# Node update of a graph network: the two table subtractions from GpSimd to VectorE, and an earlier place for a copy

### What is the reference?

```python
tot = jnp.clip(jax.ops.segment_sum(mj, src, num_segments=N), 1e-08, None)
h = _ln(h + agg / tot[:, None], gn, bn)
...
for i in range(L):                       # L = 4
    Q = _ln(h @ Wq[i], gq[i], bq[i])
    K = _ln(h @ Wk[i], gk[i], bk[i])
    ...                                  # scores, softmax over the edges of a node
    aggi = jax.ops.segment_sum(alpha[:, None] * m, src, num_segments=N)
    z = jnp.concatenate([h, aggi], axis=-1) @ Wu[i]
    z = jnp.where(z > 0, z, 0.01 * z)
    h = _ln(h + z, go[i], bo[i])
```

### Which lines change?

Both subtractions are taken out of GpSimd's list and put into VectorE's: the first behind the variance of the projections, the second behind `finish_nodes`. In ScalarE's list `table_high` stands two places earlier, ahead of `square` and `qk_deviation`. GpSimd keeps the clearing of the sums and the prefilling.

```diff
@@ vector
+                    def table_rest(t):
+                        if tabling:
+                            e.wait_ge(t_high, q0 + t + 1)
+                            e.tensor_tensor(WT[:, tile(t), :], WT[:, tile(t), :], TT[:, 0, tile(t), :], ALU.subtract).then_inc(t_rest, 1)
+
+                    def table_low(t):
+                        if tabling:
+                            e.wait_ge(t_mid, q0 + t + 1)
+                            e.tensor_tensor(TT[:, 2, tile(t), :], WT[:, tile(t), :], TT[:, 1, tile(t), :], ALU.subtract)
+
...
-                    stages([(1, centre), (3, qk_variance), (1, variance), (3, qk_scale), (1, finish_nodes), (-1, average), (3, qk_finish)])
+                    stages([(1, centre), (3, qk_variance), (4, table_rest), (1, variance), (3, qk_scale), (1, finish_nodes), (4, table_low), (-1, average), (3, qk_finish)])
@@ scalar
-                    stages([(1, hundredth), (2, flat_nodes), (0, flat_pairs), (1, square), (3, qk_deviation), (4, table_high), (1, deviation), (2, qk_square),
+                    stages([(1, hundredth), (2, flat_nodes), (0, flat_pairs), (4, table_high), (1, square), (3, qk_deviation), (1, deviation), (2, qk_square),
                             (2, keep_own), (4, table_middle)])
@@ gpsimd
-                    def table_rest(t):
...
-                    def table_low(t):
...
-                    stages([(4, table_rest), (1, clear), (4, table_low)])
+                    stages([(1, clear)])
```

More of the change, by code:

```diff
@@ L1117, in clear @@
                             e.memset(ACC[:, tile(t), :], 0.0)
-                    def table_rest(t):
-                        if tabling:
-                            e.wait_ge(t_high, q0 + t + 1)
-                            e.tensor_tensor(WT[:, tile(t), :], WT[:, tile(t), :], TT[:, 0, tile(t), :], ALU.subtract).then_inc(t_rest, 1)
-                    def table_low(t):
-                        if tabling:
-                            e.wait_ge(t_mid, q0 + t + 1)
-                            e.tensor_tensor(TT[:, 2, tile(t), :], WT[:, tile(t), :], TT[:, 1, tile(t), :], ALU.subtract)
                     if tabling:
```

### Where does the old version spend its time?

One profiled execution on the slowest core, in us unless ns is written; L12 is line 12 of the kernel. 1 busy time (PEld: TensorE's weight loads), 2 busy tenths in 40 slices (PEclk: granted clock), 3 DMA queues, 4 the chain that ended last, 5 costly groups with the idle time before them and its releaser, 6 DMA issues. The chain is left out here.

```text
span 9627.1 us, 316243 instructions
## 1 busy us (share of the span) xinstructions
PE 7870.1 (82%) x153756; PEld 6971.4 (72%) x100934; DVE 6119.4 (64%) x16053; ACT 5561.4 (58%) x16291; POOL 5526.1 (57%) x7877
## 2 busy tenths in 40 slices
PE   5566666666666599999969997999799979997999
PEld 5455555555555488888858886888688868886999
DVE  5554444444544488888878886788688868884111
ACT  0343443444434388888848885888588858883000
POOL 2255555555555455555538885888588848882000
PEclk9766666666666699999979997999799969997999
DMA  9411111111111166676737772677377727773655
GB/s 375 158 37 37 36 38 36 37 37 37 37 37 37 46 222 215 227 229 219 228 116 237 233 235 99 227 233 236 103 237 233 231 97 238 235 234 147 258 237 217
DMA packets 690264, 1541.51 MB, mean 160 GB/s; under 512 B 90636, under 2 KB 394132, under 8 KB 684315
## 3 DMA queue, kind: packets, MB, share of 16 engines
q1 hardware_dynamic: 629373, 1438.50, 43.7%
q0 software_dynamic: 52768, 77.90, 2.6%
q10 hardware_dynamic: 6654, 4.72, 0.2%
HBM read 1101.49 MB, written 419.29 MB: 158 GB/s over the span
## 5 line engine op out<-in xcount | busy, mean ns | idle before, releaser
L870 POOL DMA_INDIRECT edge_records<-rec_space,slot_all x1600 | 1584.8, 991 | 1641.4 <-DVE slot_all L860 1183.5
L1835 ACT ACTIVATE vals<-carry_h,weight 128x49 f32<-128x49 f32 x9604 | 2320.7, 326 | 6.6
L411 PE MATMUL psum<-TT,hd_t 128*128 128x97 bf16 x9604 | 1381.9, 208 | 126.4 <-DMA hs_t<-one_hots 121.6
L405 PE MATMUL psum<-TT,hd_t 128*128 128x97 bf16 x19208 | 1446.1, 208 | 0.0
L411 PEld LDWEIGHTS psum<-TT,hd_t 128*128 128x128 fp8e4 x9604 | 939.5, 98 | 425.4 <-issue 134.7
L809 ACT COPY one_bsT<-psum 49x500 f32<-49x500 f32 x400 | 207.9, 568 | 1765.7 <-remote 1125.9
L1880 POOL TENSOR_TENSOR vals<-vals 128x343 f32<-128x343 f32 x1372 | 1075.0, 784 | 92.9
L1875 POOL TENSOR_TENSOR vals<-vals 128x343 f32<-128x343 f32 x1372 | 1042.1, 760 | 6.2 <-ACT vals L1835 6.2
L405 PE MATMUL psum<-ts,hs_t 128*128 128x49 bf16 x19208 | 922.4, 184 | 0.0
L1740 DVE SCALAR_TENSOR_TENSOR xks<-recs,psum 128x343 f32<-128x343 f32 x1372 | 696.1, 507 | 353.9 <-PE psum L405 345.0
L1712 PE MATMUL psum<-vals,hs 128*128 128x147 bf16 x9604 | 874.0, 234 | 25.3 <-POOL vals L1880 24.5
(11 more groups left out here) (344 smaller groups left out, 19079.9 us busy)
## 6 DMA issues: line engine op xcount, KB each, us to landing
AJ<-adjacency SPq DMA_DIRECT2D x35, 5488.0 KB, 16.7
recs<-attributes SPq DMA_DIRECT2D x196, 686.0 KB, 5.6
hs<-one_hots SPq DMA_DIRECT2D x392, 336.0 KB, 3.1
one_hots<-hots SPq DMA_DIRECT2D x343, 336.0 KB, 4.1
edge_records<-zeros SPq DMA_DIRECT2D x49, 2278.5 KB
recs_g<-edge_records SPq DMA_DIRECT2D x343, 325.5 KB, 5.1
recs<-attributes SPq DMA_DIRECT2D x196, 514.5 KB, 3.6
hd_t<-one_hots SPq DMA_DIRECT2D x196, 448.0 KB, 4.7
```

Of the source, the lines that this page charges most:

```text
L405: return e.add_instruction(mybir.InstMatmult(name=nc.get_next_instruction_name(), engine=mybir.EngineType.PE, ldweights=False, start_tenso ...
L411: e.matmul(out, hot, parts[0], start=True, stop=False)
L870: e.indirect_dma_start(REC[:, :], bass.IndirectOffsetOnAxis(ap=slot_all[:, i % 4, s:s + 1], axis=0), rec_rings[:, (i // 2) % 4, s, i % 2, ...
L1835: last = e.activation(vals[:, c, 0, :], carry_h[:, par(back), c, :], ACT.Copy, scale=weight[:, par(back), c:c + 1])
```

### What were the times without the change?

| | |
|---|---|
| time, median of 3 runs | 9607.16 us (9581.59 to 9618.17) |
| profiled execution, its time and its span | 9628.86 us, 9627.1 us |
| stretch of the fourth node update with tables, 7778 to 7884 us: busy PE, DVE, ACT, POOL | 66.21, 75.81, 43.09, 32.13 us |
| granted TensorE clock in that stretch | 0.52 |
| ScalarE first copy L1101, second copy L1106, median of 28 | 1.027, 1.045 us |
| GpSimd first subtraction L1122, second L1127, median of 28 | 2.117, 1.992 us |
| VectorE `qk_finish` L1039, shortest and median of 28 | 0.850, 0.853 us |
| fourth update: end of the last `qk_finish` to the end of the last GpSimd subtraction | 7875.74 to 7883.39 us |

### What happened to the run time?

Change in run time: +0.36%.

The changed kernel takes 9622.51 us (median of 42 runs) against 9587.05 us for the kernel before (median of 42 runs beside it): ratio 1.0036, 95% interval 1.0026 to 1.0046. That is 34.5 us of 9587 (24.9 to 44.1), on the stated side. The time of 9622.51 us lies inside the stated range of 9620 to 9670, 2.5 us above its lower end.

The account below looks back on a forecast made before the run. The prediction took VectorE as busiest in the table updates, in a ring with ScalarE and TensorE. Step losses less the gains of the sixth step and the end made +10 us an update, +40 us in all: 9647 us, range 9620 to 9670.

Parts of the forecast that it names:

- the stated side: Whole kernel: slower, forecast 9647 us; chances 0.32 slower by over 0.5%, 0.63 within 0.5%, 0.05 faster by over 0.5%.
- Where the time goes: Four node updates that build tables, about 105 us each: net +10 us an update, +40 us in all.
- VectorE's work: Per tile in those updates: 2.5 to 2.8 us removed, twice 1.22 us added, so VectorE's work hardly changes.
- The chain: L1033's end through TensorE, square and second copy to the second subtraction: 5.57 us, VectorE standing about 2.8 us.
- The step: A full table tile step: 4.95 + 1.22 + 5.57 + 1.22 + 1.27, 14.2 us against 11.83, or 2.4 more.
- All steps of the fourth update: Four full steps lose 2.75, 2.4, 2.35, 2.9 us, fifth 2.8; sixth gains about 0.35; end shrinks 7.65 to 4.8.
- The way to the other side: Chain behind L1033 shrinks, VectorE hardly waits, only the end's gain is left: some 4 us an update, 9590 us.
- the first copy, moved up: ScalarE's order in a tile step: keeps the first subtraction from waiting and delays the square harmlessly; no size given.

### Why was the prediction right?

The main cause of the 34.5 us: the second subtraction was put into VectorE's strict order ahead of the division, `qk_finish` and the next tile's centring, while the copy it needs stands in ScalarE's order behind the square of the projections, which waits for TensorE. VectorE stood 2.77 us per full tile step for it (16.9 us in the fourth update, 0 before), and the step grew from 11.83 to 13.93 us. The growth is smaller than the wait because the next tile's centring hung on that copy in the kernel before as well: its input is made by a small scaling on ScalarE behind it. What is new is the 2.36 us from the end of the copy to that centring, with the subtraction, the division and `qk_finish` in it, where it was 0.38 us before.

```profile
7832.18 3.27 PE L979 MATMUL psum<-WQK,node_t 48*128 48x96 f32 x14 [2.34 <-DVE qk L1033]
```

(This is the projection in the kernel before; in the changed kernel it takes 3.27 us too.) With only that copy moved ahead of the square, and VectorE's list and work untouched, the step is 11.32 us, the four updates take 391.4 us in place of 449.2 (5.8 us of that are steps at a higher TensorE clock), and the kernel is faster than before (ratio 0.9983, 0.9970 to 0.9997).

Below, part one of a tile step runs from the start of the centring (L998) to the end of the scaling of the projections from PSUM (L1033), part two from there to the next centring. A hold is the time by which a VectorE instruction took longer while GpSimd subtracted. Point by point:

- Where the time goes. The prediction placed the whole effect in the four node updates with tables, +10 us each, +40 us in all. Measured: +10.85, +8.74, +10.51 and +8.66, in sum +38.8 us; by the medians, ratio 1.0036, 34.5 us. The forecast of 9647 us lies above the 9622.51 measured mainly because it started from 9607.16 us, the median of three runs, where 42 runs gave 9587.05. That the sum came so near to 40 is in part luck: 2.0 us of it are a step of the third update that ran at a higher TensorE clock in the profile before, and the first update, without mixing, lost 4.0 us in its first full step (9.82 to 13.81) where the forecast, made on the fourth update, had 2.75.
- VectorE's work. It was said to stay almost equal, about 2.45 us added per tile against holds of 2.5 to 2.8 us that end. Measured: twice 1.224 us added, and VectorE busy 76.78 us in the fourth update against 75.96. Right. But not all of a hold's end is time saved, and the sum rightly did not take it so: it subtracted only the 1.0 us at L1000 (`centre`), in part one, and let the rest, at the multiplication by the gain (L1035), disappear in part two. With the first subtraction alone on VectorE the latter hold ended as well, and part two stayed 5.88 us.
- The chain. From the end of L1033 over TensorE's projection, its square and the second copy to the start of the second subtraction the sum had 5.57 us; measured 7789.96 - 7784.44 = 5.52. VectorE was to stand about 2.8 us; measured 2.77.
- The step. 14.2 us was forecast, 13.93 measured. The term that was too large is the stretch from division to the next step: 1.22 for the subtraction and 1.27 for division and `qk_finish`, where their starts overlap the previous ends (7792.29 - 7789.96 = 2.33 us in place of 2.49), and 0.1 us less in part one.
- All steps of the fourth update. For the four full ones losses of 2.75, 2.4, 2.35 and 2.9 us were forecast; measured 2.74, 2.10, 1.62 and 2.56. For the fifth 2.8, measured 2.80 (8.23 to 11.03). For the sixth a gain of 0.35, measured 0.29 (6.75 to 6.46). For the end 7.65 to 4.8, measured 4.74. Together the measured terms make +8.6 of the update's 8.66 us, where the forecast terms made +10.0.
- The way to the other side was that the chain behind L1033 would shrink, as the holds end and TensorE starts earlier. It did not: from the end of L1033 to the end of the second copy it is TensorE's projection of 3.27 us, a square of 0.73, a copy of 0.47 and the second copy of 1.04, the same in both kernels, 5.49 us before and 5.50 after.
- That the first copy, moved up, would be harmless: the full change fits it, as part one grew only from 5.95 to 6.08 us; the change without that move was not run. It is not harmless by itself: with GpSimd still subtracting, that move alone cost 0.24% (ratio 1.0024), because it pulled GpSimd's hold onto part one, which has no slack: there an instruction of 0.17 us took 2.13, and part one 7.92 us in place of 5.95.

What ties it together is a ring of two parts per tile. In part one VectorE sets the time; in part two TensorE and ScalarE do, and VectorE has slack. The first subtraction on VectorE adds to part one (1.13 us when it was moved alone, ratio 1.0024) about what the end of the hold at L1000 gives back (1.0 us). The second subtraction adds nothing as work: made one step later, when its input has long been there, the whole kernel takes as long as before (ratio 0.9998, 0.9986 to 1.0011). It costs only where its wait, and what stands behind it, lengthen part two from 5.88 to 7.85 us.

### What carries over to other kernels?

When work moves to the busiest engine, its sum of busy time says little if the engine's order is strict: ask of each moved instruction when its input is ready at that place in the list, and what stands behind it. Split the period of the loop at the hand-over between engines; only what is added to a part in which the engine sets the pace costs its length, only a hold that ends there gives something back, and a wait for the other engines costs where it pushes the hand-over back to them. A moved consumer wants its producer moved too: here one ScalarE copy two places further up turned 0.36% slower into 0.17% faster (0.03 to 0.30%), each against the kernel before beside it. Whether that place of the copy would have paid without the change as well was not tried.

### What did the runs show of the hardware that had not been expected?

- The hold by GpSimd does not depend on the size of the VectorE instruction, nor on its having two inputs from SBUF. In the kernel before with only ScalarE's first copy moved up, L1005, with 7 values a partition and one tensor input, took 2.13 us, from 0.01 us after the start of GpSimd's 2.12 us subtraction to 0.02 us after its end, against 0.17 otherwise. In the same kernel the reduction L1011 once began at 7789.90, 0.34 us after a GpSimd subtraction, and took its usual 0.51 us, and all 28 of L1033, with one input in PSUM, took 0.856 to 0.858 us, though eight of them began while GpSimd subtracted. The Trainium skill, "SBUF — State Buffer", section "Who interferes with whom", says that VectorE and GpSimd share one pair of ports under an exclusive lock held for a whole instruction, that `tensor_scalar` in its two-port modes and, beside a GpSimd instruction that reads SBUF, operations with two SBUF inputs take part in it, and that `tensor_reduce` does not. These traces agree as to which instructions are held and for how long; the ports and the mode they do not show.
- Which VectorE instruction is held is decided by where one copy stands in ScalarE's order: in the same tile step (the second full one of the fourth update) it was L1035 in the kernel before, 2.70 us, and L1005 with the first copy moved up, 2.13 us, while L1035 took its undisturbed 0.86.
- The code ahead of the first update, the same in all six kernels, ended at 4866 to 4959 us in the six profiled executions. That spread of 93 us is more than twice the effect measured here, and is why one profile came out 44 us quicker for a kernel whose median is 35 us longer. What makes it was not tried.
